# 114 small TensorE products around the table of rows of a graph-and-experts kernel

## What was changed

TensorE makes 30 products of 128x128 bf16 by 128 columns right after the ranks, ahead of the wait for the table's operands, and 84 more right after the table. They multiply a unit matrix by ones and write to bank 3 of PSUM, which nothing reads before the experts' own products start it anew. They wait for nothing. Nothing else is changed.

```diff
         mm.then_inc(rank_ps, 1)
 
+        turn_over(3, 30)
         for n in range(TOP * NT):
             k, t = n // NT, n % NT
             pe.wait_ge(spots_made, k + 1)
             mm = pe.matmul(bank(1)[:, 0:GT], at_place[:, k, t, :], in_tile[:, 1, k, t, :],
                            start=(n == 0), stop=(n == TOP * NT - 1))
         mm.then_inc(table_ps, 1)
+        turn_over(3, 84)
```

## The program it belongs to

```python
edge_index = jnp.stack([src, dst])
x = x + _L0_gnn_ref(_layernorm(x, axis=-1), edge_index, L0_gnn_W1, L0_gnn_b1, L0_gnn_W2, L0_gnn_b2)
x = x + _L0_ffn_ref(_layernorm(x, axis=-1)[None], ...)[0]

# in _L0_gnn_ref, twice, with a relu between:
h = x @ W
out = segment_sum(h[row] * (dis[row] * dis[col])[:, None], col) + b
# in _L0_ffn_ref:
logits = einsum('btd,ed->bte', x, router_w) + router_b
topk_val, topk_idx = top_k(logits, 2)
cw = einsum('btk,btke->bte', softmax(topk_val), one_hot(topk_idx, 8))
h1, h2 = split(einsum('btd,efd->btef', x, fc1_w) + fc1_b, 2, axis=-1)
y = einsum('bteh,edh->bted', silu(h1) * h2, fc2_w) + fc2_b
out = einsum('bted,bte->btd', y, cw)
```

## Where the time went without the edit

| | |
|---|---|
| median of 3 runs | 759.71 us (756.62 to 759.88) |
| profiled execution, its own time | 756.51 us |
| its span | 754.5 us |
| mean granted clock of TensorE | 0.972 of full speed |
| TensorE products busy | 695.9 us (92%), 3571 of them |
| VectorE busy | 479.9 us (64%) |
| ScalarE busy | 269.7 us (36%) |

### Profiler output for the unedited kernel

How to read it: one execution, slowest core, us unless ns; L and a number is a source line. 1 busy time by engine, 2 the same in 40 slices (tenths; PEclk the granted TensorE clock), 3 DMA queues, 4 the chain that set the end, 5 groups by cost and what they waited for, 6 DMA issues and landing times.

```text
span 754.5 us, 10813 instructions
## 1 busy us (share of the span) xinstructions
PE 695.9 (92%) x3571; PEld 537.8 (71%) x3571; DVE 479.9 (64%) x959; ACT 269.7 (36%) x381; POOL 101.1 (13%) x83
## 2 busy tenths in 40 slices
PE   3876999999999992899999999999999999999993
PEld 1533545588988882678887887887878787888882
DVE  6888769832328687484468377387878685465342
ACT  5475112233320315141154254355554542141221
POOL 3000000000000001121122122122313132121111
PEclk9999999999999995799999999999999999999997
DMA  7000001000009322701571661858494932232111
GB/s 243 1 1 2 0 5 53 1 1 0 1 2 362 140 85 94 278 20 38 191 269 28 239 222 29 290 170 300 160 327 141 335 132 41 69 141 43 28 28 28
DMA packets 22970, 85.66 MB, mean 114 GB/s; under 512 B 4458, under 2 KB 4714, under 8 KB 15760
## 3 DMA queue, kind: packets, MB, share of 16 engines
q1 hardware_dynamic: 17216, 71.62, 25.0%
q0 software_dynamic: 5712, 13.48, 8.9%
HBM read 72.85 MB, written 12.24 MB: 113 GB/s over the span
## 4 chain that ended last, share of the span: by engine, by line
PE 80%; DVE 9%; ACT 5%; issue 4%; DMA 1%; DVEq 0%; POOL 0%; ACTq 0%; SPq 0%; POOLq 0%
PE ps L1348 42%; PE ps L583 8%; PE ps L657 6%; PE ps L622 6%; PE ps L485 5%; PE ps L1328 5%; DVE wlo L1453 5%; PE ps L642 4%; ACT whi L1402 2%; PE ps L467 1%; PE ps L670 1%; DVE ysb L1441 1%; ACT xnT L716 1%; DVE a L1468 1%; ACT apart L706 1%
## 5 line engine op out<-in xcount | busy, mean ns | idle before, releaser
L1348 PE MATMUL ps<-whi,xlo 128*128 128x512 f32 x384 | 106.2, 399 | 0.0
L1348 PE MATMUL ps<-whi,xhi 128*128 128x512 f32 x384 | 104.2, 393 | 0.7 <-ACT xhi L1397 0.7
L1348 PE MATMUL ps<-wlo,xhi 128*128 128x512 f32 x384 | 103.7, 392 | 0.0
L1453 DVE TENSOR_TENSOR wlo<-raw,whi 128x2048 fp32r<-128x2048 f32 x45 | 101.7, 2285 | 2.8 <-ACT whi L1402 2.7
L1410 ACT ACTIVATE ahi<-ps 128x512 fp32r<-128x512 f32 x48 | 28.8, 599 | 167.2 <-PE ps L1328 167.2
L1348 PEld LDWEIGHTS ps<-whi,xhi 128*128 128x128 f32 x384 | 72.6, 189 | 16.7 <-ACT xhi L1397 1.1
L1348 PEld LDWEIGHTS ps<-wlo,xhi 128*128 128x128 f32 x384 | 72.6, 189 | 15.6
L1348 PEld LDWEIGHTS ps<-whi,xlo 128*128 128x128 f32 x384 | 70.9, 190 | 13.9
L1288 POOL DMA_INDIRECT xg<-expert_inputs,next_i x26 | 40.9, 1571 | 275.6 <-DVE next_i L1448 259.4
L1402 ACT ACTIVATE whi<-raw 128x2048 fp32r<-128x2048 f32 x42 | 77.2, 1905 | 0.0
L1009 DVE TENSOR_SCALAR hot<-iota,key 128x640 bf16<-128x640 f16 x208 | 66.5, 382 | 14.9 <-PE ps L583 10.7
(11 more groups left out here) (208 smaller groups left out, 900.2 us busy)
## 6 DMA issues: line engine op xcount, KB each, us to landing
raw<-in_wall SPq DMA_DIRECT2D x48, 1024.0 KB, 5.9
bias<-in_fc1b SPq DMA_DIRECT2D x8, 1024.0 KB, 8.0
xres<-in_x SPq DMA_DIRECT2D x3, 768.0 KB, 6.3
expert_inputs<-xn SPq DMA_DIRECT2D x9, 256.0 KB, 2.1
out<-xres SPq DMA_DIRECT2D x9, 256.0 KB
Wg<-in_W SPq DMA_DIRECT2D x2, 1024.0 KB, 8.0
bias<-in_fc2b SPq DMA_DIRECT2D x8, 256.0 KB, 9.1
xg<-expert_inputs,next_i POOLq DMA_INDIRECT x26, 5.3
```

What stands on the lines that cost most here:

```text
L1348: mm = pe.matmul(o, l[:, k, :], w(e, c)[:, k, :], start=start and n == 0, stop=stop and n == len(steps) - 1)
L1453: v.tensor_tensor(wlo_flat(place(e, c)), loaded(e, c), whi_flat(place(e, c)), ALU.subtract)\
```

## Measured

The kernel needs nearly the same time, 0.4% less.

The changed kernel takes 753.73 us (median of 8 runs, 753.11 to 756.33), the kernel before 757.41 us (8 runs beside it, 755.71 to 759.88). The ratio is 0.996, with an interval of 0.9944 to 0.9976: a gain of 0.4%, 3.0 us by the ratio and 3.7 us by the medians.

A forecast was written before the change was run, and what follows sets the result against it. TensorE was taken to wait for VectorE's routing and the row fetch, then to bound the experts. A 3.5 us clock gain against 0.5 us of filler delay gave about 3 us net; forecast 756.2 us, between 752.5 and 759.5.

The forecast's parts named there:

- What the clock is worth: Eight transposes and first expert products behind the table: full clock saves 1.0 us and 2.55 us, 3.5 us in all.
- What the filler's length costs: 84 products behind the table: they end up to 1.7 us after the rows land; 0.5 us taken as cost.
- The pace of the filler at full clock: Filler products on TensorE: 0.053 us each at full clock, about 0.107 us at half.
- The 30 ahead of the table: From 290.2 us, 3.2 us long, ending before the table's operands at 295.3: cost nothing, probably bring nothing.
- Nothing behind takes it back: Behind the first node rows, experts bound by TensorE: the 3.5 us are all on the path and look kept.
- The opposite outcome: Behind the table: clock stays down, the 84 last until 307.1, rows wait 2.8 us; 762.5 us. Slower by over 0.5%: 0.07.
- The guess on the spread: Runs before differ by about 3 us; slow ones may have a later clock rise, which would be gained too.

## Review

### Why the prediction was right

- **Main cause.** The gain is the clock of TensorE. The 84 products behind the table keep the engine at work while it waits for the fetch of the first node rows, the clock goes from 1.2 to 2.4 GHz inside them (granted clock 0.50 from 300 to 304 us, 1.00 from 306 us on), and the first expert work then runs at 2.4 GHz. With the 84 alone, the 30 ahead of the table left out, the kernel took 754.92 us beside 758.93 us of the kernel before (ratio 0.9929, 0.9904 to 0.9955); with the 30 alone 758.49 us (0.9991); with 84 products of 1 column instead of 128, the same number of instructions but hardly any work in the array, and done after 2.38 us, 758.9 us beside 758.69 us (0.9995).
- **What the clock is worth.** It was put at 3.5 us: 2.55 us on the first expert products, which ran at half clock for 5.1 us, and 1.0 us on the eight transposes ahead of them. The traces show 2.38 us on the first forty expert products (11.75 to 9.37 us) and 1.09 us on the transposes (1.98 to 0.89 us), 3.47 us in all. Against this trace of the kernel before the term was right. In a second trace of that kernel the clock rose earlier and the forty products took 10.87 us, which makes the two gains 2.6 us in all, so the term varies from one execution to the next.
- **What the filler's length costs.** It was put at 0.5 us, from a possible 0 to 1.7. The changed kernel's trace shows 1.06 us from the landing of the rows to the first transpose, twice the 0.5, and the transposes start 7.39 us behind the table instead of 6.21, 1.18 us later than in the kernel before. With the 84 alone it was 0.36 us from the landing (306.81 to 307.17). The length beyond the landing is paid in full: with 168 instead of 84 products the filler took 12.08 us instead of 7.39 and the kernel 760.46 us, no better than before. The term was right in kind, lies between the two traces, and was too small for the trace of the changed kernel itself.
- **The pace of the filler at full clock.** The 84 products by which the 168 exceed the 84 took 4.69 us, 0.056 us each, where the prediction had 0.053 from the starts of sixteen, read to a tenth. The Trainium skill, "TensorE: Matmul & The Clock Gate", section "Wait — 56ns, not 53.3ns?", gives 55.6 ns from start to start at 128 columns and full clock, and the trace agrees.
- **The 30 ahead of the table** were said to cost and bring nothing. That held: with them alone the ratio was 0.9991 (0.9971 to 1.001). In the changed kernel's trace the clock did rise behind them, for some 3.5 us, but the stretch in which it was up had little of TensorE's work in it: mostly a wait for VectorE.
- **Nothing behind takes it back.** Right. From 326 to 700 us TensorE is busy 373.60 us of 374 in the changed kernel and 373.62 before, and from the end of the first forty expert products to the end of the span it is 435.72 us in the changed kernel and 435.68 before. What is won ahead of the experts stays won.
- **The opposite outcome** that was named, 762.5 us if the small products did not bring the clock up, did not come about: they did in each of the three traces with 84 or more of them at full width. It is not an idle fear, though. With 40 instead of the 84 the clock was still at half when the expert products began in the profiled execution, and the kernel took 757.18 us beside 758.93 us.
- **The number.** 756.2 us was predicted from a before of 759.71 us (three runs); with more runs the before was 757.41 us and the change brought 753.73 us. The net gain of about 3 us that was worked out is the 3.0 us of the ratio 0.996; the 2.5 us between 756.2 and 753.73 are mostly the before, whose three runs lay high. That the two figures of 3.0 us meet is in part luck: by the ratio's interval the gain is 1.8 to 4.2 us, and from the end of the table to the end of the first forty expert products the changed kernel's trace is 2.28 us shorter than one trace of the kernel before and 1.44 us shorter than another. The predicted range, 752.5 to 759.5 us, also holds the time of the kernel before, so it is the traces and not the range that bear the mechanism out.
- **The guess on the spread,** that the slower executions of the kernel before have a later clock rise, is not borne out. The moment of the rise does vary: in two traces of that kernel it came 5.1 and 3.2 us behind the first expert product, worth 1 us of difference. But the later rise is that of the faster execution (756.51 us), the earlier one that of the slower (758.61 us). The slower one is longer by what lies ahead of the table, which ends 2.9 us later; 1.8 us of that is a wait ahead of the second aggregation, 70 us earlier, that the faster one does not have. The runs of before reach from 756 to 762 us, and these two parts do not cover it all. The Trainium skill, "TensorE: Matmul & The Clock Gate", section "What's actually happening", says that the number of slow products at a kernel's start varies from run to run of one kernel; these two traces, with 5.1 and 3.2 us behind the first expert product, agree.

Open stays whether the 30 cost a little: the 84 alone have the better ratio (0.9929 against 0.996), but the intervals overlap and the two were timed on different occasions. Open, too, is why the 84 alone gain 5.4 us by the ratio (3.4 to 7.3), where their trace is only 2.99 us shorter from the table to the end of the forty products than the first trace of the kernel before.

### What to carry to other kernels

When TensorE waits some 6 us for a DMA and a long compute-bound part follows, look at the granted clock of the first microseconds behind the wait: here half of a 5 us slow stretch, and half of the transposes, could be bought back with products that nothing reads, for a delay of 0.4 to 1.1 us behind the landing. Size the filler so that it ends with the wait, from the pace at either clock level; a filler of 40 products ended with the clock still at half, and each product beyond the landing costs its full time. Put it directly ahead of the work that shall profit: a rise that comes before another idle stretch is lost, as the one behind the 30 was.

Where an execution varies by as much as the change is worth, compare a stretch bounded by the same instructions in both traces, not the spans, and take a second trace of the unchanged kernel: here the stretch itself differed by 0.84 us between the two.

### What the hardware showed that was not expected

The clock fell well before the long waits, while TensorE still had work. In the kernel before it went from 1.00 to 0.50 at about 284.9 us. Ahead of that the engine had run transposes and products of 8 columns, with one idle gap of 1.3 us. The sixteen 8-column products behind it then ran at half clock, 3.08 us for all. Windows of the kernel before:

```profile
284.00:284.50 0.50, 0.34 (x3) 0.34 (x4) 0.43 (x5) 0.00 (x0) 0.00 (x0) 1.00 0.00 0
284.50:285.00 0.50, 0.50 (x7) 0.50 (x5) 0.43 (x5) 0.15 (x1) 0.00 (x0) 0.87 0.10 29
285.00:285.50 0.50, 0.50 (x4) 0.50 (x4) 0.20 (x2) 0.48 (x2) 0.00 (x0) 0.50 0.84 258
```

In the changed kernel's trace the clock fell at about 284.7 us, inside the same gap of 1.3 us.

The time from the start of steady work to the rise was not the same from one execution to the next: 3.9 us into the filler with the 84 alone and 5.5 us in the changed kernel, with the same 84 products. So the same 84 products are 6.64 or 7.39 us long, against 6.3 us from the table to the landing of the rows, and a length that ends with the landing in one execution need not do so in the next.
